# An attention step in new orders, with shared PSUM banks dealt out anew and the row maxima transposed once per half of the heads

### Which function is being tuned?

```python
def reference(x, ...):
    h = tok(x)                       # 5 frames x 128 -> 256 channels, relu, batch norm
    h = h + attn(layernorm(h))       # below
    h = h + ffn(layernorm(h))        # 256 -> 768 -> 256, activations and weights quantized
    return h

def attn(x):                         # x: (16, 252, 256), 16 heads of 16
    q, k, v = heads(x @ Wq), heads(x @ Wk), heads(x @ Wv)
    sim = einsum('bhid,bhjd->bhij', q, k) * scale + bias(rel_emb)   # relative position buckets
    sim = where(causal_mask, mask_value, sim)
    attn = softmax(sim, axis=-1)
    return merge(einsum('bhij,bhjd->bhid', attn, v)) @ Wo + bo
```

### What was edited?

The three lists of stages get new orders. The rings of banks 6 and 7 are written as names with what frees each, and sorted by the order in which TensorE takes them: bank 6 now holds q, conv, x2T and onT, bank 7 mTB, k, v, xT, mTA and xnT. The maxima tile mx is laid out by half of the heads, with the two query tiles of a head in neighbouring columns and zeros up to 72 columns, and one transposition of 126 x 72 replaces two matmuls against the identity per half; the negated copy is 16 x 126 instead of 8 x 252. The queries, q's high and low parts and the negated maxima are stored as two halves of 126 columns, each padded to 128, instead of 252 padded to 256.

```diff
--- before.py
+++ after.py
@@ -46,6 +46,7 @@
 FLOOR = 1e-12
 CH, UW = 8, 3 * 2 * N
 P1_ROWS, P2_ROWS = 65, 66
+MXW = 72
 TWO_ONES = float(np.ones(2, np.float16).view(np.float32)[0])
 
 
@@ -151,7 +152,7 @@
         kS = [sba(f"k_st{i}", [128, H, NP], F16) for i in range(2)]
         va = [sba(f"va{i}", [128, 2, H, 32]) for i in range(2)]
         qh, ql, kh, kl = (sba(n, [128, 2, NP], F16) for n in ("qh", "ql", "kh", "kl"))
-        mneg = sba("mneg", [H // 2, 2, NP], F16)
+        mneg = sba("mneg", [H, 2, NP // 2], F16)
         qks = sba("qks", [128, 2])
         wam = sba("wam", [128, 8])
         wal = sba("wal", [128, 8])
@@ -172,7 +173,7 @@
         nb, nb2 = sba("nb", [128, 2]), sba("nb2", [128, 2])
         xn, xn2 = sba("xn", [128, 2, C]), sba("xn2", [128, 2, C])
         xnh, xnl = sba("xnh", [128, KT, N], F16), sba("xnl", [128, KT, N], F16)
-        mx = sba("mx", [128, 2, H])
+        mx = sba("mx", [128, 2, MXW])
         sbr = sba("sbr", [128, 4, 2 * N])
         pt = sba("pt", [128, 2, 3, 2 * N])
         osb = sba("osb", [128, G, N])
@@ -352,6 +353,20 @@
             bias_terms(pool)
             pool.wait_ge(S["vec_ready"], 5)
 
+        def halves(t):
+
+            return t[:].rearrange("p h (t n) -> p h t n", t=2)
+
+        def rows_of(t, name):
+
+            return halves(t)[:, :, :, 0:TT] if name[0] == "q" else t[:, :, 0:N]
+
+        def split_of(bank, name):
+
+            if name[0] == "q":
+                return bank[:, 0:2 * N].rearrange("p (m t n) -> p m t n", m=2, t=2)
+            return bank[:, 0:2 * N].rearrange("p (m n) -> p m n", m=2)
+
         def dve_first(dve):
             nc.vector.memset(nhalf[:], -0.5).then_inc(S["nhalf_set"], 1)
             nc.vector.memset(epsc[:], EPS).then_inc(S["nhalf_set"], 1)
@@ -361,9 +376,12 @@
             for t in kS:
                 nc.vector.memset(t[:].rearrange("p h n -> p (h n)").bitcast(F32), TWO_ONES
                                  ).then_inc(S["dve_init"], 1)
-            for t in (qh, ql, kh, kl):
+            for t in (qh, ql):
+                nc.vector.memset(halves(t)[:, :, :, TT:NP // 2], 0.0).then_inc(S["dve_init"], 1)
+            for t in (kh, kl):
                 nc.vector.memset(t[:, :, N:NP], 0.0).then_inc(S["dve_init"], 1)
-            nc.vector.memset(mneg[:, :, N:NP], 0.0).then_inc(S["dve_init"], 1)
+            nc.vector.memset(mneg[:, :, TT:NP // 2], 0.0).then_inc(S["dve_init"], 1)
+            nc.vector.memset(mx[:].rearrange("p a n -> p (a n)"), 0.0).then_inc(S["dve_init"], 1)
             dve.wait_ge(S["lines_ps"], 2)
             nc.vector.tensor_copy(lt_s[:, TT - 1:LINE], ps[0:H, 0, TT - 1:LINE]).then_inc(S["lines_sb"], 1)
             nc.vector.tensor_copy(ln_s[:, 0:N], ps[0:H, 1, 0:N]).then_inc(S["lines_sb"], 1)
@@ -446,20 +464,20 @@
             return [(kind, off, n) for n in range(first, end)]
 
         P2, P1 = pieces("P2", 0, 0, 12), pieces("P1", 1, 0, 12)
-        PE_ORDER = [P2[0], P2[1], ("mTB", 0, 0), P2[2], P2[3], ("q", 1, 0), ("q", 1, 1), ("k", 1, 0), ("k", 1, 1),
-                    P2[4], P2[5], ("conv", 2, 0), P2[6], ("conv", 2, 1), P2[7], ("conv", 2, 2), ("PV", 0, 0),
-                    P2[8], ("conv", 2, 3), P2[9], ("conv", 2, 4), P2[10], ("PV", 0, 1), ("conv", 2, 5),
-                    P2[11], ("v", 1, 0), P1[0], ("v", 1, 1), P1[1], P1[2],
-                    ("PV", 0, 2), P1[3], ("xT", 3, 0), P1[4], ("PV", 0, 3), P1[5], ("x2T", -1, 0), P1[6],
-                    ("OT0", 0, 0), ("OT1", 0, 0), P1[7], ("mTA", 1, 0), P1[8], ("onT", 0, 0), P1[9], P1[10],
-                    ("xnT", 2, 0), P1[11], ("wo", 0, 0), ("wo", 0, 1)]
-        DVE_ORDER = [P2[0], ("h2", -1), P2[1], P2[2], ("stats2", -1), ("ql", 1), P2[3], ("kl", 1), P2[4], P2[5]
-                     ] + P2[6:12] + P1[0:3] + [("stats", 2), P1[3], ("ax", -2), P1[4], ("xl", 3), P1[5],
-                     ("on", 0, 0), P1[6], ("on", 0, 1), P1[7], P1[8], P1[9], ("onl", 0), P1[10], P1[11], ("xnl", 2)]
-        ACT_ORDER = [("mnegB", 0), P2[0], P2[1], ("qh", 1), P2[2], ("kh", 1), P2[3], P2[4], P2[5], P2[6],
-                     ("osb", 0, 0), P2[7], P2[8], ("xn2", -1), P2[9], P2[10], ("relu", 2), P2[11],
-                     ("osb", 0, 1), ("va", 1), ("osb", 0, 2), ("xh", 3), ("osb", 0, 3), ("x2", -1), ("xn", 2),
-                     ("mnegA", 1), ("onh", 0), ("xnh", 2)]
+        PE_ORDER = [P2[0], ("q", 1, 0), P2[1], ("mTB", 0, 0), ("q", 1, 1), P2[2], ("k", 1, 0), P2[3], ("k", 1, 1),
+                    P2[4], ("conv", 2, 0), P2[5], ("conv", 2, 1), ("conv", 2, 2), ("conv", 2, 3), P2[6], P2[7], P2[8],
+                    ("PV", 0, 0), ("conv", 2, 4), ("conv", 2, 5), ("v", 1, 0), ("v", 1, 1), P2[9], P2[10], P2[11],
+                    ("PV", 0, 1), P1[0], P1[1], P1[2], P1[3], P1[4], ("xT", 3, 0), ("PV", 0, 2), ("PV", 0, 3), P1[5],
+                    ("x2T", -1, 0), ("OT0", 0, 0), ("OT1", 0, 0), P1[6], ("mTA", 1, 0), P1[7], P1[8], ("onT", 0, 0),
+                    P1[9], ("xnT", 2, 0), P1[10], P1[11], ("wo", 0, 0), ("wo", 0, 1)]
+        DVE_ORDER = [P2[0], P2[1], ("ax", -2), ("ql", 1), P2[2], P2[3], P2[4], P2[5], ("h2", -1), ("kl", 1), P2[6],
+                     ("stats2", -1), P2[7], P2[8], P2[9], P2[10], P2[11], P1[0], P1[1], P1[2], ("stats", 2), P1[3],
+                     P1[4], ("xl", 3), P1[5], ("on", 0, 0), ("on", 0, 1), P1[6], P1[7], P1[8], ("onl", 0), P1[9],
+                     ("xnl", 2), P1[10], P1[11]]
+        ACT_ORDER = [("mnegB", 0), ("qh", 1), P2[0], P2[1], ("kh", 1), P2[2], P2[3], P2[4], P2[5], P2[6], P2[7],
+                     ("relu", 2), ("va", 1), P2[8], ("osb", 0, 0), P2[9], P2[10], ("osb", 0, 1), P2[11], ("xn2", -1),
+                     ("osb", 0, 2), ("xh", 3), ("osb", 0, 3), ("x2", -1), ("xn", 2), ("mnegA", 1), ("onh", 0),
+                     ("xnh", 2)]
 
 
         FF_BANKS = len(ff_banks)
@@ -467,7 +485,7 @@
         FF_DVE = {(-2, ("stats", 2)): [("wlo", 0, 2)], (-1, P1[2]): [("wlo", 0, 3)],
                   (B - 1, P2[11]): [("ffabs", 0)], (B - 1, ("on", 0, 1)): [("ffint", 0)],
                   (B - 1, ("onl", 0)): [("ffval", 0), ("ffpow", 0)],
-                  (B, ("stats2", -1)): [("fflo", 0, j) for j in range(FF_BANKS)], (B, ("ax", -2)): [("ax", -1)]}
+                  (B, ("stats2", -1)): [("fflo", 0, j) for j in range(FF_BANKS)] + [("ax", -1)]}
         FF_ACT = {(-2, ("relu", 2)): [("whi", 0, 2)], (-1, ("relu", 2)): [("whi", 0, 3)],
                   (-1, ("va", 1)): [("flipT", 0, i) for i in range(4)],
                   (-1, ("xh", 3)): [("flipT", 0, i) for i in range(4, 8)],
@@ -494,10 +512,12 @@
 
 
 
-        MISC = [[("mTB", "mneg_r", 2, 2, 0), ("q", "ql_r", 1, 1, 1), ("conv", "relu_r", 1, 1, 2),
-                 ("xnT", "xnl_r", 1, 1, 2)],
-                [("k", "kl_r", 1, 1, 1), ("v", "va_r", 1, 1, 1), ("xT", "xl_r", 1, 1, 3), ("x2T", "x2_r", 1, 1, -1),
-                 ("mTA", "mneg_r", 2, 1, 1), ("onT", "onl_r", 1, 1, 0)]]
+        RINGS = [("conv", "q", "onT", "x2T"), ("k", "mTB", "v", "xnT", "xT", "mTA")]
+        FREED = {"mTB": ("mneg_r", 2, 2, 0), "q": ("ql_r", 1, 1, 1), "conv": ("relu_r", 1, 1, 2),
+                 "xT": ("xl_r", 1, 1, 3), "xnT": ("xnl_r", 1, 1, 2), "k": ("kl_r", 1, 1, 1), "v": ("va_r", 1, 1, 1),
+                 "x2T": ("x2_r", 1, 1, -1), "mTA": ("mneg_r", 2, 1, 1), "onT": ("onl_r", 1, 1, 0)}
+        taken = [st[0] for st in PE_ORDER]
+        MISC = [[(name, *FREED[name]) for name in sorted(ring, key=taken.index)] for ring in RINGS]
         misc_at = {m[0]: (r, i) for r, ring in enumerate(MISC) for i, m in enumerate(ring)}
         misc_bank = {name: MB + r for name, (r, i) in misc_at.items()}
         misc_bank |= {"OT0": OB, "OT1": OB + 1, "wo": OB}
@@ -645,7 +665,7 @@
                         wait(pe, "stack_in", 96 * (c + 1))
                     score_free(pe, st, b)
                     heads, w = piece_heads(part)
-                    qt = slice(0, TT) if w == TT else slice(TT, N)
+                    qt = slice(0, TT) if w == TT else slice(NP // 2, NP // 2 + TT)
                     dst = ps[0:TT, score_bank[name, part], 0:2 * N]
                     nc.tensor.matmul(dst, antib[0:TT], biasN[0:TT, heads[0]:heads[-1] + 1, N - w:N],
                                      start=True, stop=True)
@@ -658,11 +678,7 @@
                     half = "AB".index(name[2])
                     wait(pe, "mx_r", 12 * c + 6 * (half + 1))
                     misc_free(pe, name, b)
-                    for t in range(2):
-                        last = nc.tensor.matmul(bank[0:H // 2, t * TT:(t + 1) * TT],
-                                                mx[0:TT, t, half * H // 2:(half + 1) * H // 2], identf[0:TT, 0:TT],
-                                                start=True, stop=True)
-                    last.then_inc(S["mT_ps"], 1)
+                    nc.tensor.transpose(bank[0:MXW, 0:TT], mx[0:TT, half], identf[0:TT, 0:TT]).then_inc(S["mT_ps"], 1)
                 elif name == "P2":
                     if part == 0:
```

(23 more changed lines are left out.)

### Where does the old version spend its time?

The page is one execution under the profiler, slowest core; times in us unless marked ns, Lnnn a source line. Parts: engine busy times, 40 slices in busy tenths (PEclk is TensorE's granted clock), DMA queues, the critical chain, the costliest instruction groups (busy, mean ns, idle before and its releaser), DMA issues. The chain is left out here.

```text
span 773.0 us, 15005 instructions
## 1 busy us (share of the span) xinstructions
PE 641.5 (83%) x5281; PEld 469.1 (61%) x5281; DVE 599.6 (78%) x967; ACT 452.7 (59%) x652; POOL 161.6 (21%) x221
## 2 busy tenths in 40 slices
PE   3579999999999999999999987699999830048998
PEld 2457877877777787778777765244543310016997
DVE  6536978887897789788878969588679998897342
ACT  1436456645654664566456625544489984976762
POOL 4320323032212312230322100000023231760000
PEclk8699999999999999999999987799999985568999
DMA  5434034404421441344043302200034242600543
GB/s 173 134 48 50 18 46 63 54 11 60 61 35 26 61 61 21 41 61 52 13 61 56 47 12 64 86 1 0 1 158 165 120 200 80 215 0 1 161 121 95
DMA packets 39206, 52.83 MB, mean 68 GB/s; under 512 B 5724, under 2 KB 31772, under 8 KB 39164
## 3 DMA queue, kind: packets, MB, share of 16 engines
q1 hardware_dynamic: 38012, 51.49, 29.9%
q10 hardware_dynamic: 1152, 0.79, 0.3%
HBM read 22.74 MB, written 16.81 MB: 51 GB/s over the span
## 5 line engine op out<-in xcount | busy, mean ns | idle before, releaser
L809 DVE TENSOR_REDUCE mx<-ps 126x2 f32<-126x504 f32 (+1 forms) x192 | 125.4, 676 | 41.8 <-PE ps L653 41.1
L800 DVE TENSOR_TENSOR sbr<-ps,biasT 126x504 f32<-126x504 f32 x192 | 124.0, 677 | 24.1 <-PE ps L675 20.1
L885 ACT ACTIVATE pt<-sbr 126x504 f32<-126x504 f32 x192 | 114.4, 616 | 24.5 <-DVE sbr L800 18.8
L650 PE MATMUL ps<-biasN,antib 126*126 126x504 bf16 x192 | 76.6, 399 | 12.3 <-DMA k_st<-kl 12.3
L653 PE MATMUL ps<-k_st,q_st 65*126 65x252 f16 (+1 forms) x512 | 74.5, 247 | 0.0
L675 PE MATMUL ps<-q_st,k_st 66*126 66x252 f16 (+1 forms) x512 | 68.7, 253 | 3.2 <-DMA q_st<-mneg 1.5
L653 PEld LDWEIGHTS ps<-k_st,q_st 65*126 65x126 f16 x512 | 60.7, 139 | 17.0 <-issue 2.4
L1161 PE MATMUL ps<-x2t,wgT 128*128 128x504 f16 x288 | 64.7, 384 | 4.0 <-DVE x2t L1315 3.3
L1161 PE MATMUL ps<-x2t,wuT 128*128 128x504 f16 x288 | 63.0, 376 | 5.1 <-ACT raws L1537 5.1
L1490 PE MATMUL ps<-wdT,raws 128*126 128x256 f16 x480 | 64.2, 276 | 0.0
L596 PE MATMUL ps<-wcT,xh 128*126 128x256 f16 x320 | 62.1, 277 | 0.7
(11 more groups left out here) (201 smaller groups left out, 1447.3 us busy)
## 6 DMA issues: line engine op xcount, KB each, us to landing
up_raw<-raws SPq DMA_DIRECT2D x11, 756.0 KB, 3.2
x2t<-up_raw SPq DMA_DIRECT2D x6, 756.0 KB, 6.4
q_st<-qh SPq DMA_DIRECT2D x32, 128.0 KB, 3.7
k_st<-kh SPq DMA_DIRECT2D x32, 128.0 KB, 5.1
res<-hall SPq DMA_DIRECT2D x16, 252.0 KB
x2t<-res SPq DMA_DIRECT2D x16, 252.0 KB
out<-x2t SPq DMA_DIRECT2D x16, 252.0 KB
raws<-up_raw SPq DMA_DIRECT2D x5, 756.0 KB, 4.3
```

The source lines that it names most:

```text
L650: nc.tensor.matmul(dst, antib[0:TT], biasN[0:TT, heads[0]:heads[-1] + 1, N - w:N], start=True, stop=True)
L800: nc.vector.tensor_tensor(sbr[0:TT, n % 4].rearrange("p (h w) -> p h w", w=w), ps[0:TT, score_bank[name, n], 0:2 * N].rearrange("p (h w) - ...
L809: nc.vector.tensor_reduce(mx[0:TT, 0 if w == TT else 1, heads[0]:heads[-1] + 1], ps[0:TT, score_bank[name, n], 0:2 * N].rearrange("p (h w) ...
L885: nc.scalar.activation(pt[0:TT, n // 3 % 2, n % 3], sbr[0:TT, n % 4], ACT.Exp).then_inc(S["exp_r"], 1)
```

### How long did it take before?

| | before |
|---|---|
| time, median of 3 | 772.99 us |
| the profiled execution's span | 773.0 us |
| TensorE matmul busy | 641.5 us (83%) |
| VectorE busy | 599.6 us (78%) |
| ScalarE busy | 452.7 us (59%) |
| GpSimd busy | 161.6 us (21%) |
| P1 maxima on VectorE (L809) | 125.4 us, 192 of 676 ns |
| P2 adds on VectorE (L800) | 124.0 us, 192 of 677 ns |

### What did the forecast say?

The prediction took TensorE to set the pace of the attention steps. Its terms, -5 (maxima) - 9.6 (orders) + 6 (new waits) = -8.6 us, gave about 764.5 us, range 752 to 777 us, 8 times in 10.

### What happened to the run time?

The kernel now needs 6.8% less time.

The kernel takes 720.06 us (median of 4 runs, 719.57 to 720.81) against 773.96 us: ratio 0.9319, 95% interval 0.93 to 0.9338, so 6.8% faster, about 54 us. The forecast was 764.5 us; its range ended at 752.

What follows compares the result with a forecast made beforehand.

Steps and rivals of the forecast that it cites:

- TensorE sets the pace: Attention steps: TensorE paces them, busy 282.71 of 300 us from 150 to 450 us, VectorE 248.05.
- TensorE idles 1.6 us of a 27 us step, VectorE 4.7 us: Attention step of about 27 us: idle time of the two engines, which wait mostly for each other.
- The first P1 piece's wait for the low part of k (kl) and x2T's for the low part of x (xl), 1.2 us a step; half of it credited for the orders, 9.6 us: TensorE's queue in attention: new orders and x2T's other ring save 0.6 us in each of 16 steps, -9.6 us.
- 6 us for waits that the new orders create: Attention steps: later kl, relu and va ahead of an exponential, and bunched conv parts add 6 us.
- The maxima: 10.6 us at most, 5 us credited: TensorE's maxima passes: four become one, saving up to 0.33 us in each of 32 halves; 5 us credited.
- part of it falls where TensorE waits anyway: Maxima passes on TensorE: some of the 10.6 us saving falls in existing waits, so only 5 us is credited.
- ScalarE's exponential behind relu and va could stall the last adds of P2 and give 781 us: P2[8]'s exponential in attention: 0.8 us stall a step, no gain by orders, 781 us; slower given chance 0.16.
- The feed-forward part stays: Part of the kernel past 530 us: unchanged by the new orders.
- The queries padded in halves cost nothing: Padded query halves: they move the same elements as before, so zero change.

### Why was the prediction wrong?

The main cause: the new orders and bank rings take about 2.8 us of TensorE's waiting out of each attention step. With them alone, and the maxima as before, the kernel took 735.63 us against 773.61 us, ratio 0.9518; the step fell from 26.54 to 23.74 us and TensorE's queue ran without a gap that the profile shows. The smaller transposition of the maxima then gave 1.03 us a step more, to 720.06 us; with the old orders it gave only 0.27 us. Orders and rings were not tried apart.

*TensorE sets the pace.* Right for the new kernel, only in part for the one before, where 0.83 us a step less on TensorE made the step 0.27 us shorter. In the new kernel TensorE is shown busy in all of 270 us of its steps. Taking 0.55 us a step from VectorE there changed nothing (718.31 us, step 22.72 against 22.71 us), but the saved time went into a longer wait for ScalarE right behind it, so that run tests one place only. And VectorE's chain is close behind: with 1.09 us a step less on TensorE the time fell only to 716.69 us, and the step by 0.18 us.

*TensorE idles 1.6 us of a 27 us step, VectorE 4.7 us.* The reading of TensorE's loss failed here, and the forecast stayed under it: even its fast end, 752 us, is 1.3 us a step. The 1.6 us was the part of the step in which TensorE was not shown busy. A matmul of 252 to 256 columns is recorded with 0.27 us, while a full queue starts one every 0.11 us; so each gap is shown some 0.16 us short, and small ones vanish. By the starts, five pauses a step come to 2.3 us: 0.85 us ahead of x2T, 0.62 us ahead of the first piece of P1, and 0.31, 0.29 and 0.24 us at three more products that mostly wait for VectorE, which no list of TensorE's waits shows. The Trainium skill, "Perfetto Trace Analysis", section "Identifying the Most-Contended Engine", says that the share of matmul busy time is not a good measure of how close TensorE is to its limit, since its instructions are pipelined, and asks for the rate of operations (MFU) and the share of weight loads instead. This case agrees on the share of weight loads: matmul busy went from 94% (282.71 of 300 us) to 100%, which looks like 6% to win, weight loads from 75% (226.25 of 300 us) to 88% (236.65 of 270 us), and the step fell by 14%. With the work on the maxima as before, a queue without shown gaps took 23.74 us a step.

*The first P1 piece's wait for the low part of k (kl) and x2T's for the low part of x (xl), 1.2 us a step; half of it credited for the orders, 9.6 us.* This is the step of the sum that failed: the new orders and rings gave 38 us, four times the credit. It priced two waits, and too low (1.2 us where the starts show 1.5 us), and treated them as delays to be added or halved. They are places where the lists of two engines cross. With just these two repaired in the kernel before (the second PV and all of v ahead of P1, x2T on the other bank), it became slower, 780.46 against 773.48 us: VectorE stood without scores for 2.07 us and, behind a late relu, without statistics for 1.94 us, and TensorE got new waits for VectorE's normalized output (0.7 us a step), for the maxima (0.7 us) and for ScalarE's va (0.4 us).

*6 us for waits that the new orders create.* They did not come: TensorE has no listed wait in 270 us of the new kernel's steps. VectorE keeps one of 8.8 us in twelve steps, 0.7 us a step; TensorE's queue shows no gap behind it.

*The maxima: 10.6 us at most, 5 us credited.* Alone the change gave 4.4 us (769.26 us; step 26.54 to 26.27), so the credit fits the old orders; in the new ones it gave 15.6 us (735.63 to 720.06), above the stated most. The bound was too low, for it counted three passes' starts and left out the small pauses around them: before, the passes and what followed each took 1.05 us of a step from start to start, after, 0.22 us. That is 0.83 of the 1.03 us; the other 0.2 us came from shorter pauses in and between the pieces of P1 and P2, whose cause stays open. And "part of it falls where TensorE waits anyway" is true of the old orders only: there, with the smaller transposition alone, TensorE came early and waited 0.7 us a step for VectorE's normalized output and 0.5 us for q's low part.

*ScalarE's exponential behind relu and va could stall the last adds of P2 and give 781 us.* It did not. VectorE's main wait there, at P2[9], is of about the size named (0.7 us a step), but it is for TensorE's products, which come late behind PV, two convolution parts and v. The new lists need each other: with only TensorE's list put back as before the new kernel took 765.52 us, with only VectorE's 751.59 us. ScalarE's was not tried alone.

*The feed-forward part stays.* Right: 311.1 us behind the last copy of the maxima before, 312.3 us after. *The queries padded in halves cost nothing*: not isolated; they are part of the 4.4 us gain of the maxima alone.

### What carries over to other kernels?

Where engines work through fixed lists and hand tiles to each other, measure TensorE by how late its starts come against the spacing in a full queue (here 2.3 us in five places of a 26.5 us step), not by its busy share (1.6 us): that is nearer to what better orders can give (2.8 us). Do not price single waits of such a loop; move stages so that the other engine still has ready work while TensorE does long blocks of something else, and change the lists together, since a repair of two waits alone can make the loop slower (780 against 773 us). A saving on the pacing engine is worth its full size only once that engine has no gaps: the same smaller transposition gave 4 us ahead of the new orders and 16 us behind them.

### What did the runs show of the hardware?

A float32 matmul of 126 columns against the identity shows as two records, started 0.109 us apart; a transposition of the same 126 columns shows as one, and the next instruction starts 0.11 us behind it. So two matmuls of 8 columns each cost four starts and one transposition padded to 72 columns one. The Trainium skill, "TensorEngine Tiling (Array Packing)", section "Restrictions", states that column tiling disables the transpose mode for float32 input; that would be a reason to pad 16 columns beyond a column tile, and no run here tried the unpadded form. ScalarE's copy of the maxima took 369 ns as 8 x 252 and 264 ns as 16 x 126: both have 2016 elements in all, so the time went by the elements of a partition, not by their total.
